# Attention and a gated recurrence on eight cores: 13 of 64 quarters turned by block moves and 32x32 transposes

**Profiler page.** The page is one execution under the profiler, slowest core; times in us unless marked ns, Lnnn a source line. Parts: engine busy times, 40 slices in busy tenths (PEclk is TensorE's granted clock), DMA queues, the critical chain, the costliest instruction groups (busy, mean ns, idle before and its releaser), DMA issues.

```text
span 578.3 us, 13168 instructions; the slowest of 8 cores (573.7 to 578.3 us)
## 1 busy us (share of the span) xinstructions
PE 540.8 (94%) x4844; PEld 385.5 (67%) x4844; DVE 447.9 (77%) x1126; ACT 328.6 (57%) x809; POOL 300.5 (52%) x426
## 2 busy tenths in 40 slices
PE   8999988999999999999999999999999999998860
PEld 6667666767666767677667666767677767766540
DVE  2887858787887878788887878788787878789747
ACT  3666655556555655566566555665565556646414
POOL 0566564655466464655465455745556464525204
PEclk9999989999999999999999999999999999999965
DMA  6800510000101010010101000010101000000002
GB/s 150 267 36 1 125 41 2 9 30 1 56 1 39 1 39 1 1 38 2 51 1 38 2 6 33 2 37 1 38 2 37 1 2 3 1 1 2 2 0 73
DMA packets 11693, 16.96 MB, mean 29 GB/s; under 512 B 1328, under 2 KB 6512, under 8 KB 11632
## 3 DMA queue, kind: packets, MB, share of 16 engines
q1 hardware_dynamic: 11088, 15.73, 9.5%
q10 hardware_dynamic: 544, 0.39, 0.3%
HBM read 15.08 MB, written 1.05 MB: 28 GB/s over the span
## 4 chain that ended last, share of the span: by engine, by line
PE 78%; DVE 10%; ACT 4%; issue 3%; DMA 3%; POOL 1%; SPq 0%; POOLq 0%; DVEq 0%; ACTq 0%
PE work L739 31%; PE work L847 21%; PE out_ps L864 10%; PE scores_ps L838 10%; ACT probs L431 2%; PE work L749 2%; DMA xq_in<-in_xq 2%; DVE probs L605 1%; DMA x_in<-in_xT 1%; DVE least L608 1%; DVE vals L520 1%; PE scores_ps L739 1%; DVE turned L616 1%; PE work L747 1%; PE work L753 1%
## 5 line engine op out<-in xcount | busy, mean ns | idle before, releaser
L305 POOL TENSOR_SCALAR probs<-probs,inverse,small 128x512 f32<-128x512 f32 x256 | 202.8, 797 | 212.7 <-DVE inverse L612 212.1
L436 ACT ACTIVATE turned<-work 128x512 f32<-128x512 f32 x128 | 76.5, 597 | 185.9 <-PE work L847 185.6
L847 PEld LDWEIGHTS work<-ident_sb,probs 128*128 128x128 f32 x1024 | 108.7, 141 | 72.4 <-issue 69.9
L847 PE MATMUL work<-ident_sb,probs 128*128 128x128 f32 x1024 | 146.7, 281 | 4.2 <-POOL probs L305 2.9
L616 DVE COPY turned<-work 128x512 f32<-128x512 f32 x128 | 87.6, 684 | 29.3 <-PE work L847 29.3
L431 ACT ACTIVATE probs<-probs,least 128x512 f32<-128x512 f32 x128 | 91.2, 714 | 3.4 <-DVE least L605 3.2
L431 ACT ACTIVATE probs<-scores_ps,least 128x512 f32<-128x512 f32 x128 | 87.0, 684 | 6.8 <-DVE least L608 6.8
L605 DVE CUSTOM_DVE_ANT_0 probs<-scores_ps,dist_sb 128x512 f32<-128x512 f32 x128 | 85.3, 685 | 6.4 <-PE scores_ps L838 5.7
L608 DVE TENSOR_REDUCE least<-scores_ps 128x1 f32<-128x512 f32 x128 | 83.8, 676 | 4.1 <-PE scores_ps L838 3.2
L864 PE MATMUL out_ps<-turned,vals 128*32 128x128 f32 x2048 | 69.2, 275 | 7.4 <-DVE turned L616 5.1
L838 PE MATMUL scores_ps<-keys,q_pairs 32*128 32x512 f32 x512 | 73.1, 640 | 0.7 <-ACT keys L412 0.7
(11 more groups left out here) (151 smaller groups left out, 710.1 us busy)
## 6 DMA issues: line engine op xcount, KB each, us to landing
x_in<-in_xT SPq DMA_DIRECT2D x16, 512.0 KB, 3.8
x<-in_x_own SPq DMA_DIRECT2D x1, 896.0 KB, 6.1
out<-xo SPq DMA_DIRECT2D x7, 128.0 KB, 1.8
x<-in_uc SPq DMA_DIRECT2D x1, 768.0 KB, 10.6
xo<-in_wx SPq DMA_DIRECT2D x1, 768.0 KB, 11.8
raw<-in_wk SPq DMA_DIRECT2D x2, 256.0 KB, 6.5
raw<-in_wv SPq DMA_DIRECT2D x1, 512.0 KB, 4.2
xq_in<-in_xq SPq DMA_DIRECT2D x2, 256.0 KB, 5.8
```

Of the source, the lines that this page charges most:

```text
L305: pool.tensor_scalar(probs[:, u % P_RING, :], probs[:, u % P_RING, :], inverse[:, u % 8:u % 8 + 1], share, ALU.mult, ALU.mult).then_inc(no ...
L436: act.activation(turned[:, u % T_RING, :, :].rearrange("p c n -> p (c n)"), bank_of(("turn", u)), ACT.Copy).then_inc(emptied[BANKS["turn", ...
L847: last = pe.transpose(dst[:, P * c:P * c + P], probs[:, u % P_RING, P * c:P * c + P], ident_sb[:, :])
```

**Timings so far.**

| | before |
|---|---|
| time, median of 3 (lowest to highest) | 578.83 us (577.57 to 580.66) |
| the profiled execution: its own time, span of its slowest core | 580.05 us, 578.3 us |
| spans of the eight cores | 573.7 to 578.3 us |
| mean granted TensorE clock, share of full | 0.977 to 0.984 |
| busy share of the span: TensorE (PE) | 94%, 540.8 us |
| VectorE (DVE) | 77%, 447.9 us |
| ScalarE (ACT) | 57%, 328.6 us |
| GpSimd (POOL) | 52%, 300.5 us |
| the DMA queue of SyncE (q1), share of 16 engines' span | 9.5%, 15.73 MB |
| the chain that ended last: TensorE, VectorE, ScalarE | 78%, 10%, 4% |

**Reference program.**

```python
# B, L, H = 16, 512, 256; 16 heads of 16; "short" keys and values with a distance bias, "long" ones without
x = layernorm(x + attn(x))
x = layernorm(x + ffn(x))

def attn(x):
    q = heads(x @ Wq)
    out_short = softmax(q @ k_s.T / 4 + decay_bias) @ v_s      # k_s, v_s = heads(x @ Wkv_short)
    out_long = softmax(q @ k_l.T / 4) @ v_l                    # k_l, v_l = heads(x @ Wkv_long)
    return (alpha * out_short + (1 - alpha) * out_long) @ Wo

def ffn(x):                                                    # the recurrence runs over the 16 batches
    for xt in x:
        f, i = sigmoid(xt @ wf.T + c @ uf.T + bf), sigmoid(xt @ wi.T + c @ ui.T + bi)
        c = f * c + i * tanh(xt @ wc.T + c @ uc.T + bc)
    return tanh(x @ wo.T + c @ uo.T + bo)
```

**Patch.** In 13 quarters (5, 9, 13, ... 53, `MOVED`; all of the short attention and the second of their batch) TensorE no longer turns the units. ScalarE writes the exponentials into a buffer (`apart`) ordered by 32-column block, GpSimd normalises there, 16 direct SBUF to SBUF transfers of 64 KB from SyncE's queue (32 partitions, 2 KB each) bring every 32x32 block to the partitions where it belongs (`blocks`), and VectorE transposes the blocks in place in four 32x32 transposes of 128 x 512 (`turn_blocks`). Such a quarter is weighed three quarters later instead of one, behind the values of that quarter. One of the four transposes of VectorE stands in the second half of quarter n + 2, one at its end, two in quarter n + 3.

With it come: `out_ps` holds the two attentions apart and has one copy instead of two, so `take_outputs` adds them in two operations more, and the first weighing of a batch waits for it; ScalarE instead of VectorE copies out the odd turned units of the quarter before a moved one, and the values behind which the weighing stands; shorter rings of keys and turned units, which free room; other places for the loads of queries and of one weight.

```diff
@@ -26,15 +26,18 @@
-Q_PARTS = [(0, 2), (2, 5), (5, 9), (9, 13), (13, 16)]
...
-PART_IN = {4: 1, 16: 2, 32: 3, 48: 4}
+Q_PARTS = [(0, 2), (2, 4), (4, 8), (8, 12), (12, 16)]
+Q_RING = 8
...
+PART_IN = {4: 1, 10: 2, 26: 3, 42: 4}
 WARM_UPS = 16
...
 NU = 4 * QUARTERS
-K_RING, P_RING, T_RING = 3, 6, 8
+K_RING, P_RING, T_RING = 2, 6, 4
...
+MOVED = range(5, 54, 4)
 WORK = 3
@@ -61,7 +64,8 @@
         if b < B:
-            second[n].append(("v", (b, c)))
...
+            (first if n - 1 in MOVED else second)[n].append(("v", (b, c)))
     for g in range(len(GROUPS) - 3):
@@ -90,16 +94,23 @@
+BY_PE = [n for n in range(QUARTERS) if n not in MOVED]
+PE_TURNED = {4 * n + j: 4 * i + j for i, n in enumerate(BY_PE) for j in range(4)}
+WEIGHED_IN = {n: n + (3 if n in MOVED else 1) for n in range(QUARTERS)}
+WEIGHED = sorted(range(QUARTERS), key=lambda n: (WEIGHED_IN[n], -n))
+WEIGHED_AT = {n: i for i, n in enumerate(WEIGHED)}
...
 TASKS, BANKS, BEFORE, AFTER = [], {}, {}, {}
...
     for n in range(-1, LAST):
-        if 1 <= n <= QUARTERS:
+        if 1 <= n <= QUARTERS and n - 1 not in MOVED:
             order += [("turn", 4 * n - 2), ("turn", 4 * n - 1)]
         order += FIRST[n]
-        if 0 <= n < QUARTERS:
+        if n in BY_PE:
             order += [("turn", 4 * n), ("turn", 4 * n + 1)]
@@ -147,17 +158,21 @@
         vals = [vals0, vals1]
-        turned = sb("turned", [P, T_RING, TC, P])
+        turned, turned_moved = sb("turned", [P, T_RING, TC, P]), sb("turned_moved", [P, 4, TC, P])
         raw = sb("raw", [P, 3072])
         wq_h, wq_l = sb("wq_h", [P, KC, H], F32R), sb("wq_l", [P, KC, H], F32R)
-        xq_in, xq_h, xq_l = sb("xq_in", [P, KC, 4 * NQ]), sb("xq_h", [P, KC, 4 * NQ], F32R), sb("xq_l", [P, KC, 4 * NQ], F32R)
+        xq_in = raw[:, 2560:3072].rearrange("p (k n) -> p k n", k=KC)
+        xq_h, xq_l = sb("xq_h", [P, KC, 4 * NQ], F32R), sb("xq_l", [P, KC, 4 * NQ], F32R)
         probs = sb("probs", [P, P_RING, L])
...
+        apart0, blocks = sb("apart0", [P, 4, 4, TC, 32]), sb("blocks", [P, 4, 4, TC, 32])
+        apart = [apart0[:, :, :, :, :], raw[:, 0:2048].rearrange("p (r u c j) -> p r u c j", r=4, u=4, c=TC)]
         zeros = probs[:, P_RING - 1, 0:H]
-        qn, q_pairs = sb("qn", [P, KC, B * NQ]), sb("q_pairs", [P, 2, KC, 2, NQ])
+        qn, q_pairs = sb("qn", [P, KC, Q_RING * NQ]), sb("q_pairs", [P, 2, KC, 2, NQ])
...
         least, total, inverse = sb("least", [P, 8]), sb("total", [P, 8]), sb("inverse", [P, 8])
-        own, ot = sb("own", [P, KC, NQ]), sb("ot", [P, KC, NQ])
+        both, own, ot = sb("both", [P, KC, 2, NQ]), sb("own", [P, KC, NQ]), sb("ot", [P, KC, NQ])
         ot_h, ot_l = sb("ot_h", [P, KC, 2 * NQ], F32R), sb("ot_l", [P, KC, 2 * NQ], F32R)
...
@@ -192,14 +209,14 @@
         ended_last = sem("ended_last")
-        stored, half_added = map(sem, ("stored", "half_added"))
+        stored, half_added, blocks_in, block_turned = map(sem, ("stored", "half_added", "blocks_in", "block_turned"))
...
         part_of = lambda t, at, n: t[:, :, :].rearrange("p g n -> p (g n)")[:, at:at + n].rearrange("p (k n) -> p k n", k=KC)
-        raw_at = {"wk": piece(0, 1024), "wk2": piece(0, 1024), "wv": piece(1024, 1024), "wq": piece(2048, 512), "wo2": piece(2560, 512),
+        raw_at = {"wk": piece(0, 1024), "wk2": piece(0, 1024), "wv": piece(1024, 1024), "wq": piece(2048, 512), "wo2": rows_part[:, 0:512].rearrange("p (k n) -> p k n", k=KC),
                   "uo": part_of(x1, 0, 512), "uc": part_of(x1, 512, 1536), "wx": part_of(xo, 0, 1536), "wo": part_of(xo, 1536, 512)}
@@ -214,6 +231,20 @@
         rows_of = lambda n: NQ * len(GROUPS[n])
+        apart_of = lambda n: apart[MOVED.index(n) % 2]
+        turned_of = lambda n, j: turned_moved[:, j] if n in MOVED else turned[:, j]
+        values_by_act = lambda arg: arg[1] == 3 and 4 * arg[0] - 3 in MOVED
+        turned_by_act = lambda u: u % 2 == 0 or u // 4 + 1 in MOVED
...
+        BLOCKS_IN = 16 * 16
...
+        def slot_free(eng, u):
...
+            was = u - P_RING
+            if was in PE_TURNED:
+                eng.wait_ge(turn_full, PE_TURNED[was] + 1)
+            elif was >= 0:
+                eng.wait_ge(exp_done, was + 1)
@@ -237,6 +268,15 @@
                 sp.dma_start(raw_at[n][:, :, cols], by_rows(wk)[:, :, cols]).then_inc(raw_in[n], 16)
...
+            def move(n):
...
+                sp.wait_ge(normed, 4 * (n + 1))
+                if n != MOVED[0]:
+                    sp.wait_ge(block_turned, 4 * MOVED.index(n))
+                for a in range(4):
+                    for r in range(4):
+                        sp.dma_start(blocks[32 * r:32 * r + 32, a, :, :, :], apart_of(n)[32 * a:32 * a + 32, r, :, :, :]).then_inc(blocks_in, 16)
@@ -267,10 +307,16 @@
                 sp.dma_start(x1[0:NQ, n, :], x_own[at:at + NQ]).then_inc(own_in, 16)
-            for b in range(3, B):
+            load_x(3)
+            load_queries(2)
+            for n in MOVED:
+                if n > 5:
+                    load_x(n // 4 + 2)
+                if n in (13, 29):
+                    load_queries(3 if n == 13 else 4)
+                move(n)
+            for b in range(MOVED[-1] // 4 + 3, B):
                 load_x(b)
-                if b in (3, 6, 10):
-                    load_queries({3: 2, 6: 3, 10: 4}[b])
             for g in range(len(GROUPS)):
...
@@ -302,8 +348,8 @@
                 share = SHORT if att_of(n) else LONG
-                pool.tensor_scalar(probs[:, u % P_RING, :], probs[:, u % P_RING, :], inverse[:, u % 8:u % 8 + 1], share,
-                                   ALU.mult, ALU.mult).then_inc(normed, 1)
+                at = apart_of(n)[:, :, u % 4, :, :].rearrange("p r c j -> p r (c j)") if n in MOVED else probs[:, u % P_RING, :]
+                pool.tensor_scalar(at, at, inverse[:, u % 8:u % 8 + 1], share, ALU.mult, ALU.mult).then_inc(normed, 1)
@@ -400,14 +446,20 @@
                 kind, arg = task
-                if kind in ("v", "wo", "xo", "xf", "xg", "cf", "cg"):
+                if kind in ("wo", "xo", "xf", "xg", "cf", "cg") or kind == "v" and not values_by_act(arg):
                     return
...
                     a, b = Q_PARTS[part]
-                    act.activation(qn[:, blk, NQ * a:NQ * b], src[:, 0:NQ * (b - a)], ACT.Copy, scale=SCALE).then_inc(done, 1)
+                    at = NQ * (a % Q_RING)
+                    if a >= Q_RING:
+                        act.wait_ge(q_spread, 2 * (b - Q_RING))
+                    act.activation(qn[:, blk, at:at + NQ * (b - a)], src[:, 0:NQ * (b - a)], ACT.Copy, scale=SCALE).then_inc(done, 1)
+                if kind == "v":
+                    b, c = arg
+                    act.activation(vals[b % 2][:, c, :, :].rearrange("p a n -> p (a n)"), src, ACT.Copy).then_inc(done, 1)
                 if kind == "k":
@@ -424,15 +476,22 @@
                 act.wait_ge(least_found, u + 1)
-                short = att_of(u // 4)
-                if u >= P_RING and not short:
-                    act.wait_ge(turn_full, u - P_RING + 1)
+                n = u // 4
+                short = att_of(n)
+                if not short:
+                    slot_free(act, u)
                 src = probs[:, u % P_RING, :] if short else scores_ps[u % 4][:, :]
-                act.activation(probs[:, u % P_RING, :], src, ACT.Exp, bias=least[:, u % 8:u % 8 + 1], scale=-1.0,
+                dst = probs[:, u % P_RING, :]
+                if n in MOVED:
+                    src = src.rearrange("p (c r j) -> p c r j", c=TC, r=4)
+                    dst = apart_of(n)[:, :, u % 4, :, :].rearrange("p r c j -> p c r j")
+                    if MOVED.index(n) >= 2:
+                        act.wait_ge(blocks_in, BLOCKS_IN * (MOVED.index(n) - 1))
+                act.activation(dst, src, ACT.Exp, bias=least[:, u % 8:u % 8 + 1], scale=-1.0,
                                accum_out=total[:, u % 8:u % 8 + 1]).then_inc(exp_done, 1)
             def turn_out(u):
-                act.wait_ge(turn_full, u + 1)
+                act.wait_ge(turn_full, PE_TURNED[u] + 1)
                 act.activation(turned[:, u % T_RING, :, :].rearrange("p c n -> p (c n)"), bank_of(("turn", u)), ACT.Copy).then_inc(
@@ -451,8 +510,10 @@
             for n in range(LAST - 1):
-                if 1 <= n <= QUARTERS:
+                if n - 1 in BY_PE:
                     turn_out(4 * n - 2)
+                    if turned_by_act(4 * n - 1):
+                        turn_out(4 * n - 1)
                 if n < QUARTERS:
@@ -465,8 +526,11 @@
                     exponent(4 * n + 2)
-                    turn_out(4 * n)
+                    if n in BY_PE:
+                        turn_out(4 * n)
                     exponent(4 * n + 3)
+                    if n in BY_PE and turned_by_act(4 * n + 1):
+                        turn_out(4 * n + 1)
                 if n in SPLIT_IN:
...
@@ -600,8 +664,7 @@
                 if att_of(u // 4):
-                    if u >= P_RING:
```

(66 more changed lines are left out.)

**Effect.** New time over old: 1.0048, so close to no change.

| | before | after |
|---|---|---|
| time, median (lowest to highest) | 579.92 us (577.57 to 581.32) | 582.19 us (579.98 to 583.58) |
| ratio to the kernel before, 95% interval | | 1.0048 (1.0028 to 1.0069) |
| span of the slowest core (all cores) | 578.3 us (573.7 to 578.3) | 579.9 us (574.3 to 579.9) |
| TensorE busy, VectorE busy | 540.8 us, 447.9 us | 526.4 us, 445.9 us |
| TensorE in the chain that ended last | 78% | 56% |

The change made the kernel slower by about half a per cent: 2.3 us between the medians, 2.8 us by the ratio. (One disturbed execution of before, of 635.39 us, counts in its median but neither in its highest time nor in the ratio.)

The account below looks back on a forecast made before the run. The prediction took TensorE to bound the steady part: 578.8 - 22 (transposes) + 9 (TensorE standing) = 566, less a little, so 565 us, range 552 to 579; faster 0.76, same 0.08, slower 0.16.

Parts of the forecast that it names:

- 22 us off for the transposes: TensorE, 13 moved quarters: two pairs of transposed units gone from each, 1.7 us a quarter, 22 us in all.
- 9 us back for TensorE's waiting: Quarters behind moved ones: TensorE stands about 0.7 us for its first units, 13 times, 9 us in all.
- TensorE bounds the steady part: Steady part before the change: TensorE busy 35.68 of 36.00 us, VectorE 28.54, ScalarE 20.54, at full granted clock.
- a moved quarter takes 1.7 us off it: Moved quarter: two pairs of transposed units go, each holding TensorE for 0.84 us.
- TensorE reaches its first own pair 2.7 us into the quarter behind a moved one: Quarter behind a moved one: 1.08 us of scores and about 1.6 us of keys precede the pair; before, 4.8 us in.
- the first unit is ready 3.2 us in and TensorE stands 0.7 us: Quarter behind a moved one: first unit estimated at 3.2 us, second at 4.0 us, so TensorE stands about 0.7 us.
- the work of VectorE is about even: VectorE per batch: loses copies of 684 ns, gets four equally long 32x32 transposes and two small operations, in a shorter span.
- ScalarE has room: ScalarE in the steady part, busy 20.54 of 36.00 us: claimed to have room; no cost entered in the sum.
- the two operations more in each batch are small: VectorE, each batch: two small operations more, counted within a balance of work called about even.
- the block moves just hold: 16 issues make 7 us, some 3 us for the last to land; first 32x32 transpose about 11 us behind last normalised unit.
- The strongest way to the other side: Moves come after VectorE's turn, delaying copies TensorE needs, 2 us or more in 13 quarters: 585 to 595 us; slower 0.16.

**Why the prediction was wrong.**

The forecast was 565 us, 22 us off for the transposes and 9 us back for TensorE's waiting; measured were 582.2 us, against 579.9 us before. The main cause: behind each moved quarter TensorE stands for work that VectorE begins too late, and the stand takes back nearly all that the move takes off TensorE. A batch of four quarters took 32.93 us before and 32.83 us after, where the work moved would give 31.25 us. 1.5 of the missing 1.6 us lie in the quarter behind the moved one, which took 8.04 us for 6.56 us of work, on all cores alike, about 19 us in 13 batches. Letting ScalarE instead of VectorE make one 0.67 us copy of values in the moved quarter shortened the next quarter by 0.47 us in the mean and the kernel by about 2.5 us (from 1.0048 to 1.0004 of the kernel before), which ties a part of the stand to VectorE's list. How the rest of it divides between VectorE's work and the bare way of a unit through four engines was not separated.

- That TensorE bounds the steady part, and that a moved quarter takes 1.7 us off it: the size was about right (two pairs gone at 0.84 us each; TensorE's busy time, in modelled records, fell by 14.4 us on the slowest cores, which count stretches at a lower clock as busy), the conclusion wrong. 99% busy said that TensorE was full, not that the others had room. With no quarter moved and the rest of the change kept, which gives VectorE two operations more, 0.9 us, in each batch, the kernel took 591.4 us; one quarter of each batch grew by 0.77 us. So VectorE, though busy for 77% of the span only, had no room there.
- That TensorE reaches its first own pair 2.7 us into the quarter behind a moved one: misread from the diff, which puts the values ahead of that pair, so it comes there 4.0 us in. With this arrival and a unit ready at 3.2 us, as forecast, there would have been no stand for it at all. With the values put back behind the pair the kernel took 599.3 us.
- That the first unit is ready 3.2 us in and TensorE stands 0.7 us: the step that failed. The quarter lost 1.5 us, twice the stand forecast. The unit was ready 4.6 us in, though the turned copies ahead of it were gone. From the first row minimum to the ready unit took 2.7 us, so 3.2 us asked for a minimum 0.5 us after the scores, and even before the change it came 1.16 us after them. After the change VectorE came in later still: copy of values, three operations of the gates, and only then the minimum, 1.87 us after the scores. The second unit, a bank and the fourth exponential then kept TensorE again; in three of the 13 quarters (18, 34, 50) the rows of a layer norm, last in VectorE's order, did so for 1.3 us. A moved quarter is short for TensorE (7.2 us) but not for VectorE and ScalarE, whose last exponential and reciprocal of it came 6.6 and 6.9 us in; what is left of their lists falls into the next quarter.
- That the work of VectorE is about even: right as a sum (447.9 and 445.9 us), and of no help, since order within the quarter set the time. The 32x32 transposes took 700 ns against 684 for a plain copy, as forecast. By the Trainium skill, "Vector Engine (DVE) Microarchitecture Reference", section 3.8, the front end that transposes sustains one element per cycle per lane; the trace agrees in so far as a transpose costs hardly more than a copy of the same 128 x 512.
- That ScalarE has room: for one copy of values more in each moved batch it had (578.6 us); with a second one the kernel took 582.7 us again. TensorE stood for its fourth exponential for 2.2 of the 20.7 us that it stood in those 13 quarters.
- That the two operations more in each batch are small: with the outputs in two operations and without their wait the kernel still took 581.4 us, so they were not what ate the gain while the quarters were moved; with none moved, they and the rest of the restructuring cost 11 us, and VectorE's row minima, right behind the outputs, came 0.67 us later. Costs on a chain do not add up.
- That the block moves just hold: right. They were issued in 10.3 us, longer than the 7 us forecast, landed in 2.0 us instead of some 3, and reached VectorE within 0.1 us of its turn. The strongest way to the other side, moves that come too late, happened once, for the first moved quarter (4.76 us).
- Not foreseen: TensorE's clock. In the profiled execution of the kernel before, one core of eight had a stretch at the lower clock in its steady part; in that of the kernel after, seven had, 16 stretches in all. Spans and clocks of three cores of the kernel after:

```profile
core 3: 578.4 us, clock 0.972
...
core 6: 574.3 us, clock 0.980
core 7: 579.9 us, clock 0.971
```

Core 6 had no such stretch and was as fast as cores of before (573.7 to 576.0 us without one). One of core 7's lies behind a moved quarter where TensorE was busy for 2.41 of 4 us:

```profile
296.00:300.00 4.00, 2.41 (x13) 1.41 (x12) 3.26 (x10) 3.52 (x10) 3.02 (x6) 1.00 0.45 106
300.00:304.00 4.00, 3.67 (x16) 1.91 (x17) 1.71 (x5) 0.41 (x2) 2.67 (x3) 0.57 0.45 104
```

The stands in the first of these rows are 0.47 us for a unit and 1.32 us for the rows of the layer norm, the latter until 300.33. The next quarter took 9.8 us instead of 8.4. Ten of the 16 stretches began like this one, within half a microsecond of the end of such a stand in quarter 18, 34 or 50; the other six behind stands of 0.7 to 2.4 us in quarters 6 and 7. A mean clock of 0.57 in the second row means a stretch at 1.2 GHz in it, the lower of the two levels. The Trainium skill, "TensorE: Matmul & The Clock Gate", Part 1, says that "the default state is throttled, and activity releases the throttle"; by that rule standing costs twice, and the trace agrees. On quarters 4 to 55 core 7, with three stretches, lost 4.0 us to core 6 (426.8 against 422.8 us). The slowest core of before had one, and lost 2.3 us to a core without (428.2 against 425.9 us). Without such stretches the two kernels are level; that the slowest core came out over the kernel before fits the two more, but no run changed the clock alone.

Outside quarters 4 to 55 the kernel after was 3 us longer (153.1 against 150.1 us), all of it from quarter 56 on: the late weighing of the last moved quarter stands there, and two batches' outputs in four operations, with no moved quarter to gain from.

**What to carry to other kernels.**

An engine that is 99% busy hides how near the next one is. Before taking work off it, cut the trace by stage and write down for the stage that gets shorter when each input becomes ready, with the other engines' whole lists ahead of it and what they bring over from the stage before; the stage ends no sooner than that. And give the second engine a microsecond more to see whether it shows: here, of 0.9 us in each batch, 0.77 showed.

**What the runs showed of the hardware.**

- A direct move of 64 KB from 32 partitions to 32 others of SBUF lands 2.0 us after its issue, but 16 of them in a row occupy SyncE for 10 us, about 0.64 us each, where the 512 KB load of x takes it 0.37 us.
- A 32x32 transpose of 128 x 512 numbers of 4 bytes by VectorE, SBUF to SBUF, took 700 ns in the mean of 52, and a copy of as many from PSUM 684 ns.
- The granted clock fell at 300.5 us behind a stage in which TensorE was 94% busy over 100 us (200 to 300) at full clock. Stands of 0.47 and 1.32 us, 2.7 us apart, came right ahead of it.
